# First attention with split bf16 scores in two passes, a buffer for each chunk of heads, and the causal mask of the second pass made by GpSimd

### What is the reference?

```python
def _L0_xattn_ref(query, key, value, Wq, bq, Wk, bk, Wv, bv, gamma, beta):
    q = jax.nn.relu(query @ Wq + bq)
    k = jax.nn.relu(key @ Wk + bk)
    v = jax.nn.relu(value @ Wv + bv)
    # reshaped to B, S, 16 heads, 8
    scores = jnp.einsum('bqhd,bkhd->bhqk', qh, kh) / jnp.sqrt(jnp.float32(D))
    scores = jnp.where(causal[None, None], scores, jnp.float32(NEG))
    probs = jax.nn.softmax(scores, axis=-1)
    out = jnp.einsum('bhqk,bkhd->bqhd', probs, vh).reshape(B, S, H * D)
    return _layer_norm(out + q, gamma, beta)

x = x + jnp.tanh(g_xattn[0]) * _L0_xattn_ref(_layernorm(x), ctx_1024, ctx_1024, ...)
x = x + jnp.tanh(g_ffn[0]) * _L0_ffn_ref(_layernorm(x), ...)      # 9 experts, top 2
x = x + jnp.tanh(g_xattn[1]) * _L1_xattn_ref(_layernorm(x), ctx_1024, ...)
x = x + jnp.tanh(g_ffn[1]) * _L1_ffn_ref(_layernorm(x), ...)      # ternary weights, 8 experts
...  # two more pairs
```

### What does the change do?

In each half the 16 heads are worked on in four chunks of four heads. Queries and keys are split into three bf16 parts each; the parts go through DRAM and come back with the nine products of parts laid out on 72 partitions (9 x 8 features), into a buffer of their own for each chunk. The first pass (scan) computes scores by query for the maximum alone. The second (weigh) computes them turned, keys on partitions, with the negative maximum added by a matmul with a selecting weight; ScalarE takes the exponential of a whole bank, and GpSimd sets the masked ones to zero. The values carry a column of ones, so that the sum of the exponentials comes with them; four heads go to four column tiles of 32. The weights of the first feed-forward layer are loaded between the slots of the attention, those of the second after the attention of both halves. ORDER has new contents.

```diff
+def slots0():
+    out = [("scan", 0, i) for i in range(6)] + [("top", 0, 0)]
+    for c in range(CHUNKS):
+        weigh, scan = [("weigh", c, i) for i in range(6)], [("scan", c + 1, i) for i in range(6 if c + 1 < CHUNKS else 0)]
+        out += weigh[0:2]
+        for i in range(4):
+            out += scan[i:i + 1] + [weigh[i + 2]]
+        out += scan[4:6]
+        if scan:
+            out.append(("top", c + 1, 0))
+        out.append(("out", c, 0))
+    return out
...
 # SyncE
+            def load_chunk(u, c):
+                sp.wait_ge(S(f"stored{u}_{c}"), 64)
+                sp.dma_start(k_chunk(u, c)[0:SPLIT, :, :], k_rows[u][c].rearrange("j i d h t -> (j i d) h t")).then_inc(S(f"ld{u}_{c}"), 16)
+                for j in range(3):
+                    sp.dma_start(q_chunk(u, c)[24 * j:24 * (j + 1), :, :], q_rows[u][c].rearrange("i d h t -> (i d) h t")).then_inc(S(f"ld{u}_{c}"), 16)
...
+                if u == 1:
+                    for v in range(2):
+                        sp.wait_ge(S(f"s_ps{v}"), AT0["weigh", CHUNKS - 1, 5] + 1)
+                    load(w1n[:, 0, :, :], a["L1_ffn_shared_w1"].rearrange("(k p) d -> p k d", p=P), "ld_w1")
...
 # GpSimd
+                for what, c, i in SLOTS0:
+                    if what == "weigh":
+                        n = 6 * c + i
+                        heads = HC4 if i % 3 == 2 else 2
+                        late_keys = exps(u, n).rearrange("p (h q) -> p h q", h=heads)[:, :, 0:P]
+                        pool.wait_ge(S(f"ex{u}"), n + 1)
+                        nc.gpsimd.affine_select(out=late_keys, in_=late_keys, compare_op=ALU.is_ge, fill=0.0, base=0,
+                                                pattern=[[0, heads], [1, P]], channel_multiplier=-1).then_inc(S(f"masked{u}"), 1)
...
 # TensorE
+            def att_scan(u, k, c, i):
+                if i == 0:
+                    pe.wait_ge(S(f"ld{u}_{c}"), 64)
+                b, g = i // 3, i % 3 - 1
+                n, heads = (P, range(HC4)) if g < 0 else (2 * P, (2 * g, 2 * g + 1))
+                o = bank(u, k % 3).rearrange("p (h k) -> p h k", k=n)
+                q0 = 256 * b + n - P
+                for j, h in enumerate(heads):
+                    mm(o[:, j, :], q_chunk(u, c)[0:SPLIT, h, q0:q0 + P], k_chunk(u, c)[0:SPLIT, h, 256 * b:256 * b + n], j == 0, False)
+                mm(o[:, :, n - P:n], ident_b[:, :], causal_b[:, :, :].to_broadcast([P, len(heads), P]), False, True).then_inc(S(f"s_ps{u}"), 1)
...
+            def att_weigh(u, k, c, i):
+                if i == 0:
+                    pe.wait_ge(S(f"top{u}"), c + 1)
+                b, g = i // 3, i % 3
+                k0 = 256 * b + P * (g // 2)
+                q0, n, heads = (256 * b + P, P, range(HC4)) if g == 2 else (256 * b, 2 * P, (2 * g, 2 * g + 1))
+                o = bank(u, k % 3).rearrange("p (h q) -> p h q", q=n)
+                for j, h in enumerate(heads):
+                    mm(o[:, j, :], k_chunk(u, c)[0:SPLIT, h, k0:k0 + P], q_chunk(u, c)[0:SPLIT, h, q0:q0 + n], j == 0, False)
+                    last = mm(o[:, j, :], pick[0:SPLIT, h, :], tops(u)[0:SPLIT, q0:q0 + n], False, j == len(heads) - 1)
+                last.then_inc(S(f"s_ps{u}"), 1)
+
+            def att_values(u, c, i):
+                if i % 3 == 0:
+                    return
+                pe.wait_ge(S(f"masked{u}"), 6 * c + i + 1)
...
+                b, last = i // 3, i % 3 == 2
+                t, q0, n = (2 * b + 1, 256 * b + P, P) if last else (2 * b, 256 * b, 2 * P)
+                for h in range(HC4):
+                    src = exps(u, 6 * c + i)[:, P * h:P * (h + 1)] if last else exps(u, 6 * c + i - 1 + h // 2)[:, n * (h % 2):n * (h % 2 + 1)]
+                    ins = mm(bank(u, 3)[32 * h:32 * h + HD + 1, q0:q0 + n], values0[:, tok(t, u), HC4 * c + h, :], src,
+                             not last, last, tile_position=(0, 32 * h))
+                ins.then_inc(S(f"pv{u}"), 1 if last else 2)
+
+            def att_out(u, k, c):
+                pe.wait_ge(S(f"sum{u}"), c + 1)
+                for t in range(HT):
+                    last = nc.tensor.transpose(bk(u, k % 3)[:, t, :], summed(u)[:, P * t:P * (t + 1)], ident[:, :])
+                last.then_inc(S(f"s_ps{u}"), 1)
+
+            def l0_attention(L, u):
...
+                    if k >= 2 and SLOTS0[k - 2][0] == "weigh" and what != "out":
+                        att_values(u, *SLOTS0[k - 2][1:])
...
 # VectorE, before the slots: the three bf16 parts of keys and queries
+                def split(which, src, name, done):
+                    parts = parts0(u, which)
+                    need(dve, name, u)
+                    step(tt(src, src, parts[:, 0, :], ALU.subtract))
+                    step(nc.vector.tensor_copy(parts[:, 1, :], src))
+                    made(tt(parts[:, 2, :], src, parts[:, 1, :], ALU.subtract), done, u)
...
 # ScalarE
-                    act.wait_ge(S(f"nmx{u}"), s + 1)
...
-                    for j in range(2):
-                        last = nc.scalar.activation(probs(u, s)[:, n * j:n * (j + 1)], bank(u, s % 2)[:, n * j:n * (j + 1)], ACT.Exp,
-                                                    bias=nmx[:, u, 2 * (s % 2) + j:2 * (s % 2) + j + 1], scale=ATT,
-                                                    accum_out=rs16[:, tok(t, u), 2 * p + j:2 * p + j + 1])
...
+                    elif what == "weigh":
+                        n = 6 * c + i
+                        act.wait_ge(S(f"s_ps{u}"), k + 1)
+                        if n >= 4:
+                            act.wait_ge(S(f"pv{u}"), n - 3)
+                        nc.scalar.activation(exps(u, n), bank(u, k % 3), ACT.Exp, scale=ATT).then_inc(S(f"ex{u}"), 1)
```

More of the change, by code:

```diff
@@ L54 @@
 ATT = float(HD) ** -0.5
+HC4 = 4
+CHUNKS = HEADS // HC4
+SPLIT = 9 * HD
+SPLIT_COLS = 3 * HC // 2
+def slots0():
[10 more added lines that the diff above has]
+    return out
+SLOTS0 = slots0()
+AT0 = {s: k for k, s in enumerate(SLOTS0)}
+HEAD0 = 4
+N0 = HEAD0 + len(SLOTS0) + 1
 ORDER = """
[L60 to L63, removed]
+0001011000000100000000010000111010001000100110111000111011011000100010000100101110110100110011001010
+1111101111001010111111111100100001010110000100t01111101111t00t10tt01011t1tt1t011010t101t1t0t00t01001
+0010001000100101f00100f01100101110101011100101001f01000011010000110011011011011010100011010101011111
+00111010111011001101010101010101010101010000110100001011111011111111111
 """
@@ L278, in turned, with parts0, q_chunk, k_chunk @@
             return big2[:, u, :].rearrange("p (b j q) -> p b j q", b=2, j=2)
-        def probs(u, s):
-            return tmp[:, u, :] if s % 3 == 2 else big[:, u, s % 3, :]
+        def parts0(u, which):
+            at = E0 * I0 + SPLIT_COLS * (2 * u + which)
+            return w_big[:, at:at + SPLIT_COLS].bitcast(BF16).rearrange("p (i t) -> p i t", i=3)
+        def q_chunk(u, c):
+            if c < 2:
+                home = qm[:, u, 2 * c:2 * c + 2, :].rearrange("p a c -> p (a c)")
+            else:
+                home = (w1t, w2t)[u][:, 8 * (c - 2):8 * (c - 1), :].rearrange("p a c -> p (a c)")
+            return home.bitcast(BF16).rearrange("p (h t) -> p h t", h=HC4)
+        def k_chunk(u, c):
+            home = late[:, u, c, :] if c < 2 else w12n[:, 8 * (2 * u + c - 2):8 * (2 * u + c - 1), :].rearrange("p a c -> p (a c)")
+            return home.bitcast(BF16).rearrange("p (h t) -> p h t", h=HC4)
+        zeros = w14[:, 0:1, 0, :]
+        pick = w14[:, 1, :, :].rearrange("p b d -> p (b d)").bitcast(BF16).rearrange("p (h k) -> p h k", h=HC4)
+        def by_depth(i):
+            return tmp[:, 1, P * i:P * (i + 1)]
+        def by_chunk(w):
+            return w.rearrange("p (c h d) -> p c d h", c=CHUNKS, h=HC4), "p (c d h) -> p c d h"
+        def tops(u):
+            return big2[:, u, 0:256].bitcast(BF16)
+        def summed(u):
+            return big2[:, u, HC:2 * HC]
+        def exps(u, n):
+            return big[:, u, n % 4, :]
         def hidden(u, i):
@@ L336, in load @@
                 sp.dma_start(dst, src).then_inc(S(what), 16)
-            for i, n in ((1, "Wk"), (0, "Wq")):
-                load(w_qkv[:, i, :], a["L0_xattn_" + n], "ld_qk")
             load(half(X, 0), tokens(a["x"], 0), "ld_x0")
             load(half(C, 0), tokens(a["ctx_1024"], 0), "ld_c0")
+            for i, n in enumerate("qk"):
+                load(tmp[i:i + 1, 1, 2 * P:3 * P], a[f"L0_xattn_b{n}"].rearrange("(o n) -> o n", o=1), "ld_b")
+            for i, name in enumerate(ROWS):
+                load(rowv[:, i, :], a[name].rearrange("(o n) -> o n", o=1).to_broadcast([P, P]), "ld_rows0" if i < 2 else "ld_rows")
             for name, n in COLS:
@@ L347, in _ @@
                 load(rows_in[at:at + n, :], src.rearrange("(n p) -> n p", p=P), "ld_cols")
[L348 to L355, removed]
@@ L362, in _, with store_chunk @@
[L362 to L366, removed]
+            def store_chunk(u, c, which):
+                if which == "k":
```

(230 more changed lines are left out.)

252 lines of the change are left out of this document (100 added, 152 removed).

### What did one profiled run look like?

How to read it: one execution, slowest core, us unless ns; L and a number is a source line. 1 busy time by engine, 2 the same in 40 slices (tenths; PEclk the granted TensorE clock), 3 DMA queues, 4 the chain that set the end, 5 groups by cost and what they waited for, 6 DMA issues and landing times.

```text
span 595.0 us, 9086 instructions
## 1 busy us (share of the span) xinstructions
PE 468.6 (79%) x3045; PEld 404.2 (68%) x3045; DVE 372.5 (63%) x1207; ACT 230.3 (39%) x656; POOL 74.8 (13%) x101
## 2 busy tenths in 40 slices
PE   4899999778888899777789987686747726699890
PEld 3699999667778798766668866464534424488790
DVE  3787877767674364564486577697787776525111
ACT  1554554313233323130572655232612323176460
POOL 4000000000513201423100000001000010301122
PEclk9999999776678999797889998796896775698796
DMA  5984000000160662457110000000000000240532
GB/s 123 280 282 130 2 3 0 2 1 0 37 180 19 181 177 82 128 165 257 51 53 2 0 1 2 0 2 1 0 0 1 0 1 1 66 121 24 171 94 66
DMA packets 56691, 40.21 MB, mean 68 GB/s; under 512 B 4515, under 2 KB 53318, under 8 KB 56646
## 3 DMA queue, kind: packets, MB, share of 16 engines
q1 hardware_dynamic: 53478, 35.90, 20.5%
q0 software_dynamic: 1536, 3.15, 1.6%
q10 hardware_dynamic: 1632, 0.59, 0.4%
HBM read 31.89 MB, written 7.73 MB: 67 GB/s over the span
## 4 chain that ended last, share of the span: by engine, by line
PE 47%; DVE 28%; issue 10%; POOL 5%; DMA 4%; ACT 3%; SPq 2%; POOLq 0%; DVEq 0%
PE ps L592 39%; PE ps L680 3%; POOL rstd L531 3%; DVE X L1574 2%; DVE st L1327 2%; DVE xs L1306 2%; DVE XN L1311 2%; PE ps L634 1%; DVE sc L1424 1%; POOL xs_rows L550 1%; DVE qm L1311 1%; DVE big L1410 1%; DVE qm L1306 1%; PE ps L617 1%; DVE tmp L1306 1%
## 5 line engine op out<-in xcount | busy, mean ns | idle before, releaser
L531 POOL TENSOR_TENSOR rstd<-veps,neg_half 128x4 f32<-128x4 f32 x22 | 22.3, 1015 | 377.1 <-DVE veps L1310 328.9
L592 PE MATMUL ps<-FB,qm 128*128 128x256 f32 (+1 forms) x256 | 62.9, 373 | 2.5 <-DVE FD L1306 1.7
L592 PEld LDWEIGHTS ps<-FC,big 128*128 128x128 f32 x420 | 58.6, 211 | 1.8 <-ACT big L1047 0.8
L592 PE MATMUL ps<-FC,big 128*128 128x8 f32 (+1 forms) x420 | 57.6, 259 | 1.1 <-DVE big L1410 0.7
L1118 ACT ACTIVATE big<-ps,nmx 128x128 f32<-128x128 f32 (+1 forms) x88 | 36.2, 416 | 52.6 <-DVE nmx L1310 52.2
L1424 DVE TENSOR_REDUCE sc<-ps 128x2 f32<-128x256 f32 (+1 forms) x64 | 35.4, 554 | 23.5 <-PE ps L592 23.4
L592 PE MATMUL ps<-qm,w_big 128*128 128x128 f32 x344 | 47.6, 290 | 0.2 <-ACT big L1148 0.2
L592 PEld LDWEIGHTS ps<-FB,qm 128*128 128x128 f32 x256 | 42.4, 208 | 5.7 <-issue 3.3
L592 PEld LDWEIGHTS ps<-qm,w_big 128*128 128x128 f32 x344 | 44.7, 206 | 0.9 <-ACT big L1148 0.4
L592 PEld LDWEIGHTS ps<-w2t,big 128*128 128x128 f32 x312 | 38.3, 196 | 4.8 <-ACT big L1169 1.8
L592 PE MATMUL ps<-w2t,big 128*128 128x128 f32 x312 | 39.4, 280 | 1.7 <-DVE X L1574 0.9
(11 more groups left out here) (321 smaller groups left out, 970.2 us busy)
## 6 DMA issues: line engine op xcount, KB each, us to landing
w_big<-in_L_ffn_W SPq DMA_DIRECT2D x16, 256.0 KB, 6.0
big<-xs_rows SPq DMA_DIRECT2D x12, 256.0 KB, 3.3
ys_rows<-big SPq DMA_DIRECT2D x12, 256.0 KB, 2.5
w12n<-in_L_ffn_W SPq DMA_DIRECT2D x9, 256.0 KB, 4.1
xs_rows<-big SPq DMA_DIRECT2D x2, 1024.0 KB, 10.7
w_big<-in_L_ffn_Wg SPq DMA_DIRECT2D x9, 176.0 KB, 3.1
w_big<-in_L_ffn_Wu SPq DMA_DIRECT2D x9, 176.0 KB, 3.2
w_big<-in_L_ffn_Wd SPq DMA_DIRECT2D x9, 128.0 KB, 3.1
```

The costliest lines, as they stand in the source:

```text
L531: nc.gpsimd.tensor_tensor(rstd[:, k, :], veps[:, k, :], neg_half[:, :], ALU.pow).then_inc(S("rstd"), 1)
L592: return nc.tensor.matmul(o, l, r, start=start, stop=stop)
```

### How fast was the old version?

| | before |
|---|---|
| median of 3 runs | 596.57 us |
| the profiled execution | 596.72 us, span 595.0 us |
| TensorE matmuls busy | 468.6 us (79%), 3,045 instructions |
| TensorE weight loads busy | 404.2 us (68%) |
| VectorE busy | 372.5 us (63%) |
| ScalarE busy | 230.3 us (39%) |
| GpSimd busy | 74.8 us (13%) |
| chain that ended last | TensorE 47%, VectorE 28%, issue 10%, GpSimd 5% of the span |
| mean granted TensorE clock | 0.861 of full speed |

### Did it help?

New time over old: 0.9746, so faster.

The changed kernel takes 580.5 us (median of 4 runs, 578.82 to 582.42) against 596.07 us (593.91 to 596.64): a ratio of 0.9746, interval 0.9699 to 0.9794. The profiled execution took 578.82 us, its span is 577.1 us. The changed kernel repeats less closely than the old one: in a later control on another chip one of its four runs took 568.55 us at a mean granted clock of 0.853, the others 582.92 to 584.78 us at 0.812 to 0.824.

The account below looks back on a forecast made before the run. TensorE was taken to bound the first attention, where the change acts. From the old 596.07 us, 38 us saved there less 13 paid for the DRAM trip and later weight loads gave 571 us, range 546 to 592.

Parts of the forecast that it names:

- main term: First attention: TensorE's work falls from about 119 us to 68 to 94, 25 to 51 saved, 38 in the sum.
- the costs: Before and after the first attention: about 8 us before the first score and about 5 us for later weight loads, 13 paid.
- That TensorE set the time, and not VectorE: First attention, 20 to 100 us: TensorE bounds it, busy 77.31 of 80 us, VectorE 65.93.
- The size of the new work: New attention on TensorE, per chunk of four heads and half: 8.5 to 11.8 us, eight times, 68 to 94 us.
- the four column tiles overlap: Value matmuls of a chunk and half: 3,072 fp32 columns take 2 us if overlapping, 5.3 us one after the other.
- 0.11 us for one bf16 pass over 256 columns: New score matmuls: one pass costs near 0.11 us, from 0.55 us for about four fp32 passes; both score passes near 5 us.
- the full clock for the new attention: New attention's TensorE work priced from old-kernel times at a granted clock of 1.00: 8.5 to 11.8 us per chunk and half.
- a colder clock: Thinner stages: with serial values, late loads and a longer maximum-to-mask chain, eats the remaining 25 us: 602 us; slower 0.12.
- The second half: First attention: chunks of both halves priced alike, 8.5 to 11.8 us eight times, 68 to 94 against 119 us.
- The trip through DRAM: Before the first score: queries and keys written, read back and split, about 8 us paid.
- the ternary weights: After the attention: they load only then and move their VectorE work to fuller stages, about 5 us paid.
- GpSimd's load: First attention: GpSimd stays below TensorE, as do VectorE and ScalarE at about 6 and 5 us per chunk and half.

### Why the prediction came out as it did, and which step missed

The forecast was 571 us, 546 to 592, faster; 580.5 us was measured, about 60% of the 25 us that were forecast (596.07 - 580.5 = 15.6). The direction and the engine were right, the clock was not, and it is luck that errors of opposite sign brought the total nearer than its main term: in the profiles the stretch from the first score to the end of the second half's attention shrank by 27.6 us (148.6 to 121.0), where 38 was forecast, and the costs, 4.0 us before the first score and 5.7 us behind the attention, were 9.7 us, where 13 was forecast.

**Main cause.** The first attention was bound by TensorE, and the change takes about two fifths of that work's time away. At full clock a chunk of four heads and 512 tokens takes 8.75 us of TensorE's time (376 records in 35 us, 94 to a chunk, measured with the clock held up by added matmuls), where the old kernel's eight steps for the same heads and tokens took 14.9 us. The changed kernel had this gain mainly from 75 to 105 us, at a clock of 0.99 (309 records in 30 us, 9.1 us for a chunk). Its first half's attention ends at 105.4 us in place of 130.0.

**That TensorE set the time, and not VectorE.** It held. VectorE relieved of 23 us in the old kernel, with TensorE's work as it was, gave 596.66 us against 599.89 (ratio 0.996, 0.9921 to 0.9999). The second score pass issued twice in the new kernel, 49,152 more columns for TensorE and nothing for the others, gave 606.96 us against 599.89 (0.982 to 1.055 of the old kernel), longer in every run than the changed kernel without it (0.952 to 0.979).

**The size of the new work: 8.5 to 11.8 us for a chunk, the lower end if the four column tiles overlap.** They overlap: four heads of 256 fp32 columns take 0.62 us together, and a chunk at full clock measured 8.75 us. The forecast's 0.11 us for one bf16 pass over 256 columns is what the trace shows, but its working, a quarter of 0.55 us, gives 0.14. By the Trainium skill, page "TensorE: Matmul & The Clock Gate", section "Why this matters for your kernels", matmuls with few weight columns, each with its output in 32 partitions of its own, run at the same time, three of them 2.38 times as fast; the trace agrees, with 0.62 us for four, where a single matmul of that length took 0.55 us in the old kernel.

**The step that missed: the full clock for the new attention.** The sum priced every column at the old stretch's granted clock of 1.00; a colder clock was named only as a way to a slower result, for stages where TensorE has less to do. In the changed kernel TensorE sat idle for the trip of queries and keys through DRAM, 5.7 us before the first half's scores and 2.75 us before the second's; after each the granted clock went to 0.50, and after the second it stayed there from 41 to 75 us although TensorE had no gap from 50 to 70. At that clock a chunk took 14.3 us, nearly the old 14.9. Filling only these two idles with nine matmuls that compute nothing gave a ratio of 0.9491 (570.17 us) against 0.9746; the first half then ended at 95.8 us, 9.6 us earlier. Its four runs took 568.55 to 573.58 us, where seven of the eight without a fill took 578.82 to 584.78 us and one 568.55. With three later waits filled as well, 565.26 us was measured against 597.44 (0.9473), with the clock at 1.00 until the first half's end. So 10 us (by the trace) to 15 us (by the ratios) went to the clock, and with it held up the kernel saves about 30 us, more than the 25 that were forecast.

The Trainium skill, page "TensorE: Matmul & The Clock Gate", section "What's actually happening", says that the default state is throttled and that activity releases the throttle. The fall after an idle and the rise after the fill agree; the 33 us at 0.50 with hardly a gap in the records do not follow from that sentence, so here the measurement decides, and why the scores alone didn't bring the clock back stays open.

**The second half.** The forecast let the work of both halves shrink alike. The second half's attention ends 40.9 us after the first half's in the changed kernel, in a second profile of it, and in the kernels with two and with five of TensorE's waits filled by useless matmuls, though the mean clock between the two ends was 0.51 in the first of these and 0.67 in the last. It was 39.9 us before. There its chunks are woven with the first half's routing, and GpSimd and VectorE, which work in order, come to them late: the changed kernel's TensorE stood 5.45 us for VectorE's last maxima, and with five waits filled it still stood 3.42 us for selects that queued behind eight scatters of about 1.26 us each (0.96 and a gap of 0.30). The queue of GpSimd alone explains little of it: with the mask back in the matmuls and no selects, the halves ended 39.3 us apart, and TensorE waited 4.16 and 5.19 us for VectorE. Nor is TensorE's work free there: with the second score pass doubled the distance was 46.2 us. That GpSimd and above all VectorE set this pace is read from the traces; no run moved the routing or the scatters.

**The costs.** The trip through DRAM moved the first score by 4.0 us (21.34 to 25.37), where about 8 was forecast; its larger price was the clock. The part behind the attention grew by 5.7 us (425.0 to 430.8), near the 5 forecast for the ternary weights, which are now loaded later. It took 424.8 us in the other profile of the old attention and 429.6 to 435.1 us in the five others of the new one, so it did grow, but whether the weights are the reason wasn't tried.

**The mask by GpSimd.** The forecast put GpSimd's load below TensorE's, which held for the busy time (103 against 430 us). With the mask back in the matmuls the kernel took 579.48 us, its runs from 569.69 to 591.92: that this part of the change gains or loses isn't shown.

### What carries over to other kernels?

Price a matmul-bound rewrite at both clock levels: work that is leaner but comes after a new wait can run at half speed long after the wait is over, and here gave back 10 to 15 us for two idles of 8.4 us in all. Where a wait can't be avoided, a few matmuls into a bank that will be overwritten cost little and can hold the clock. Before moving work to an engine with idle time, look at what that engine does in order just then for the other half of the data.

### What did the runs show that was not expected?

- With the second score pass issued twice, the granted clock stayed at 0.50 from 60 to 90 us, TensorE busy for 30.00 of 30 us by its records.
- The clock did not fall during the second idle of the changed kernel: scores restarted at 40.37 us, TensorE ran at 1.00 until 41.5, and only then went to 0.50.
- In the kernel with five waits filled the clock of the first half's stretch was 1.00 and the four runs lay within 561.62 to 569.38 us.
